# Reordering the last tile of a gated recurrence with FFN: gates 0 and 1 first, the FFN product of chunk 3 last, in token halves

**Profile.** The page is one execution under the profiler, slowest core; times in us unless marked ns, Lnnn a source line. Parts: engine busy times, 40 slices in busy tenths (PEclk is TensorE's granted clock), DMA queues, the critical chain, the costliest instruction groups (busy, mean ns, idle before and its releaser), DMA issues.

```text
span 716.5 us, 9954 instructions
## 1 busy us (share of the span) xinstructions
PE 708.1 (99%) x3194; PEld 588.8 (82%) x3194; DVE 531.4 (74%) x897; ACT 241.5 (34%) x405; POOL 25.4 (4%) x38
## 2 busy tenths in 40 slices
PE   8999999999999999999999999999999999999996
PEld 8888888888888888888888888888888888888875
DVE  6898677776768768686786777767687686867756
ACT  3643323323233342333333234232333423333231
POOL 5000000000000000000000000000000000000000
PEclk9999999999999999999999999999999999999999
DMA  8825416253251533406254162532516334061502
GB/s 261 181 89 114 121 28 136 73 123 112 57 119 59 136 99 89 112 34 150 84 117 118 25 139 70 121 113 55 120 59 135 99 87 112 36 149 26 117 2 61
DMA packets 117247, 70.49 MB, mean 98 GB/s; under 512 B 11504, under 2 KB 108272, under 8 KB 117232
## 3 DMA queue, kind: packets, MB, share of 16 engines
q1 hardware_dynamic: 115088, 68.59, 38.9%
q10 hardware_dynamic: 1984, 1.70, 0.8%
q0 software_dynamic: 160, 0.01, 0.0%
HBM read 37.77 MB, written 16.78 MB: 76 GB/s over the span
## 4 chain that ended last, share of the span: by engine, by line
PE 98%; DMA 1%; DVE 0%; ACT 0%; SPq 0%; issue 0%
PE pj L794 97%; DMA x_tok<-in_L_attn_x_dram 1%; PE tp L800 0%; PE tp L794 0%; PE pj L912 0%; DVE stats L506 0%; ACT gate L446 0%; DVE xn_q L514 0%; DVE yT L669 0%; DVE gate L666 0%; DVE y L671 0%; SPq L268 0%; PE tp L850 0%; DVE mean_rstd L508 0%; DVE var_eps L510 0%
## 5 line engine op out<-in xcount | busy, mean ns | idle before, releaser
L587 DVE SCALAR_TENSOR_TENSOR zh<-pj,bias,z 128x512 f32<-128x512 f32 x64 | 48.0, 750 | 104.2 <-PE pj L794 94.6
L403 ACT ACTIVATE z<-pj,bias 128x512 f32<-128x512 f32 x64 | 44.0, 687 | 233.5 <-PE pj L794 231.0
L794 PE MATMUL pj<-xT_hi,wz_hi 128*128 128x512 f32 (+1 forms) x260 | 100.4, 386 | 0.0
L794 PE MATMUL pj<-xT_hi,wz_lo 128*128 128x512 f32 (+1 forms) x260 | 100.3, 386 | 0.0
L794 PE MATMUL pj<-xT_lo,wz_hi 128*128 128x512 f32 (+1 forms) x260 | 100.3, 386 | 0.0
L794 PE MATMUL pj<-xT_hi,wh_hi 128*128 128x512 f32 (+1 forms) x260 | 100.3, 386 | 0.0
L794 PE MATMUL pj<-xT_hi,wh_lo 128*128 128x512 f32 (+1 forms) x260 | 100.3, 386 | 0.0
L794 PE MATMUL pj<-xT_lo,wh_hi 128*128 128x512 f32 (+1 forms) x260 | 100.3, 386 | 0.0
L794 PE MATMUL pj<-h_hi,wg_hi 128*128 128x512 f32 (+1 forms) x256 | 98.8, 386 | 0.0
L794 PE MATMUL pj<-h_hi,wg_lo 128*128 128x512 f32 (+1 forms) x256 | 98.7, 386 | 0.0
L794 PE MATMUL pj<-h_lo,wg_hi 128*128 128x512 f32 (+1 forms) x256 | 98.7, 386 | 0.0
(11 more groups left out here) (94 smaller groups left out, 1129.8 us busy)
## 6 DMA issues: line engine op xcount, KB each, us to landing
x_q<-in_L_attn_x_dram SPq DMA_DIRECT2D x64, 256.0 KB, 5.1
x_tok<-in_L_attn_x_dram SPq DMA_DIRECT2D x15, 1024.0 KB, 5.0
xn_q<-x_tok SPq DMA_DIRECT2D x240, 64.0 KB, 2.1
out_dram<-y SPq DMA_DIRECT2D x60, 256.0 KB, 4.3
gate<-in_L_attn_W_g_dram SPq DMA_DIRECT2D x4, 256.0 KB, 8.2
x_tok<-in_L_attn_x_dram SPq DMA_DIRECT2D x2, 256.0 KB, 4.0
x_tok<-in_L_attn_x_dram ACTq DMA_DIRECT2D x2, 256.0 KB, 4.3
hid<-in_L_ffn_Ws_dram SPq DMA_DIRECT2D x4, 128.0 KB, 5.8
```

Of the source, the lines that this page charges most:

```text
L403: act.activation(z[:, c % 2, :], u[:, :], ACT.Sigmoid, bias=bias[:, c:c + 1]).then_inc(z_a_ready, 1)
L587: dve.scalar_tensor_tensor(zh[:, c % 2, :], pj_bank(Z_H + 2 * c + 1)[:, :], bias[:, K + c:K + c + 1], z[:, c % 2, :], ALU.add, ALU.mult).t ...
L794: mm = pe.matmul(dst, st, mv, start=(i == 0 and j == 0), stop=end)
```

**Starting point.**

- median of 3 runs: 718.02 us (717.97 to 718.5)
- profiled execution, its own time: 718.36 us
- its span: 716.5 us
- PE busy: 708.1 us (99%)
- DVE busy: 531.4 us (74%)
- ACT busy: 241.5 us (34%)
- chain that ended last: PE 98%, DMA 1%

**Computes.**

```
xn   = layernorm(x)
z    = sigmoid(xn @ W_z + b_z);  ht = xn @ W_h + b_h
h[t] = (1 - z[t]) * h[t-1] + z[t] * ht[t]          # scan over the tokens
gate = sigmoid(h @ W_g + b_g)
ffn  = square(relu(xn @ W_s1)) @ W_s2
out  = x + gate * h + ffn
```

**Patch.** In the last tile, gate products 0 and 1 come first, then FFN 0, FFN 1, gate 2, FFN 2, gate 3 in two token halves, and FFN 3 in two token halves. VectorE transposes the x of chunk 3 once (x_by_feat), adds it to the gated halves, then adds the FFN halves and transposes the sums straight into y. SyncE stores chunks 0 to 2 in four transfers; of chunk 3, ScalarE's queue stores two of four quarters of the first half and three of four of the second.

```diff
-        yT = sb("yT", [P, 2, G, Q])
+        x_by_feat = sb("x_by_feat", [P, TOK])
...
-        GATE_LAST = [10, 14]
-        OUT_LAST = [11, 15, 12, 13]
-        HALVED = (2, 3)
+        GATE_LAST = [10, 11, 14, 16]
+        OUT_LAST = [12, 13, 15, 18]
...
-            early, late = slice(0, HALVED[0] * Q), slice(HALVED[0] * Q, P)
-            sp.wait_ge(y_ready, K * (NT - 1) + HALVED[0])
+            early, late = slice(0, (K - 1) * Q), slice((K - 1) * Q, P)
+            sp.wait_ge(y_ready, K * (NT - 1) + K - 1)
...
-                sp.wait_ge(y_ready, K * (NT - 1) + K + 2 * half)
+                sp.wait_ge(y_ready, K * (NT - 1) + K + half)
                 g = half_groups(half)
-                for q in range(2 if half else NQ):
+                for q in range(1 if half else 2):
...
-                for m in range(HALVED[0] if last else K):
+                for m in range(K - 1 if last else K):
...
+                    for half in range(2):
+                        act.wait_ge(products_done, PU * t + GATE_HALVES[half])
+                        act.activation(gate[:, K - 1, half_tokens(half)], gate_bank(half)[:, half_tokens(half)], ACT.Sigmoid,
+                                       bias=bias[:, 3 * K - 1:3 * K]).then_inc(gate_ready, 1)
+                    for half in range(2):
+                        act.wait_ge(y_ready, K * t + K + half)
+                        g = half_groups(half)
+                        for q in range(1 if half else 2, NQ):
+                            act.dma_start(out_quad[q, :, (NT - 1) * G:NT * G, feats(K - 1)][:, g, :],
+                                          y[q * Q:(q + 1) * Q, g, feats(K - 1)]).then_inc(y_stored, 16)
...
+                def turn_residual():
+                    m = K - 1
+                    dve.transpose(x_by_feat[:, :].rearrange("p (g r) -> p g r", r=Q), x_q[:, :, feats(m)]).then_inc(residual_turned, 1)
+                def gate_plus_residual(half):
+                    m, tok = K - 1, half_tokens(half)
+                    dve.wait_ge(gate_ready, K * t + K + half)
+                    dve.tensor_tensor(gate[:, m, tok], gate[:, m, tok], h[:, m, tok], ALU.mult).then_inc(gated_ready, 1)
+                    dve.wait_ge(gated_ready, K * t + K + half)
+                    dve.wait_ge(residual_turned, 1)
+                    dve.tensor_tensor(gate[:, m, tok], gate[:, m, tok], x_by_feat[:, tok], ALU.add).then_inc(residual_added, 1)
+                def plus_ffn_half(half):
+                    m, tok, g = K - 1, half_tokens(half), half_groups(half)
+                    dve.wait_ge(products_done, PU * t + OUT_HALVES[half])
+                    dve.wait_ge(residual_added, half + 1)
+                    dve.tensor_tensor(gate[:, m, tok], out_bank(half)[:, tok], gate[:, m, tok], ALU.add).then_inc(sum_ready, 1)
+                    dve.wait_ge(sum_ready, K * t + K + half)
+                    dve.transpose(y[:, g, feats(m)], gate[:, m, tok].rearrange("p (g r) -> p g r", r=Q)).then_inc(y_ready, 1)
...
-                    for m in range(HALVED[0]):
+                    for m in range(K - 1):
                         gated(m)
                         plus_ffn(m)
                         turn_y(m)
                         plus_x(m)
                         if m == 0:
-                            out_plus_x(2)
-                            out_plus_x(3)
-                    for half in range(2):
-                        for m in HALVED:
-                            turn_gated_half(m, half)
+                            turn_residual()
+                    gate_plus_residual(0)
+                    gate_plus_residual(1)
+                    plus_ffn_half(0)
+                    plus_ffn_half(1)
...
                     pe.wait_ge(zh_ready, K * t + 3)
+                    gate_product(1)
+                    pe.wait_ge(z_a_ready, 2 * (K * t + 3) + 2)
                     pe.wait_ge(hid_lo_ready, KF * t + KF)
                     out_product(0)
...
+                    pe.wait_ge(zh_ready, K * t + 4)
+                    out_product(1)
+                    pe.wait_ge(hid_ready, KF * t + 1)
+                    gate_product(2)
+                    pe.wait_ge(hid_ready, KF * t + 2)
                     out_product(2)
...
                     pe.wait_ge(gate_ready, K * t + 1)
...
+                    gate_product(3, gate_bank(0), half_tokens(0))
+                    gate_product(3, gate_bank(1), half_tokens(1))
+                    pe.wait_ge(gate_ready, K * t + 2)
+                    out_product(3, out_bank(0), half_tokens(0))
                     pe.wait_ge(bound_step, 5)
...
+                    out_product(3, out_bank(1), half_tokens(1))
```

More of the change, by code:

```diff
@@ L156, in minlstm_gated_moe_kernel @@
             sem(n) for n in ("sum_ready", "y_turned", "y_ready", "y_stored"))
-        out_turned, plus_x_ready = sem("out_turned"), sem("plus_x_ready")
+        residual_turned, residual_added = sem("residual_turned"), sem("residual_added")
         bound_step, dist_summed, flag_ready = sem("bound_step"), sem("dist_summed"), sem("flag_ready")
@@ L223, in feats @@
             return slice(m * Q, (m + 1) * Q)
-        LAST_HALVES = {(m, half): PU - 2 + 2 * half + i for half in range(2) for i, m in enumerate(HALVED)}
+        GATE_HALVES, OUT_HALVES = (PU - 1, PU), (PU + 1, PU + 2)
         def half_groups(half):
@@ L233, in half_tokens, with gate_bank, out_bank @@
             return slice(half * (TOK // 2), (half + 1) * (TOK // 2))
-        def last_bank(m, half):
-            return tp[m - HALVED[0]] if half else pj_bank(LAST_HALVES[m, 0])
+        def gate_bank(half):
+            return tp[1] if half else pj_bank(GATE_LAST[K - 1])
+        def out_bank(half):
+            return tp[0] if half else pj_bank(GATE_LAST[K - 1] + 1)
         block = ctx.enter_context(nc.Block())
@@ L652, in next_x @@
                             xT_lo_part(t + 1, k)
[L654 to L660, removed]
@@ L662, in turn_gated_half @@
-                def turn_gated_half(m, half):
-                    tok, g, n = half_tokens(half), half_groups(half), 2 * half + m - HALVED[0]
-                    dve.wait_ge(gate_ready, K * t + HALVED[0] + n + 1)
-                    dve.tensor_tensor(gate[:, m, tok], gate[:, m, tok], h[:, m, tok], ALU.mult).then_inc(gated_ready, 1)
[L667 to L671, removed]
+                def turn_residual():
+                    m = K - 1
+                    dve.transpose(x_by_feat[:, :].rearrange("p (g r) -> p g r", r=Q), x_q[:, :, feats(m)]).then_inc(residual_turned, 1)
@@ L859, in gate_product, with out_product @@
                           ).then_inc(products_done, 1)
-                def out_product(m):
+                def out_product(m, bank=None, tok=slice(0, TOK)):
+                    bank = bank or pj_bank((OUT_LAST if last else OUT)[m])
                     if first:
                         pe.wait_ge(w_ready["w2"], m + 1)
-                    three(pj_bank((OUT_LAST if last else OUT)[m])[:, :],
-                          [(columns(w2_hi, f, m), columns(w2_lo, f, m), hidT_hi[:, f, :], hidT_lo[:, f, :]) for f in range(KF)],
+                    three(bank[:, tok],
+                          [(columns(w2_hi, f, m), columns(w2_lo, f, m), hidT_hi[:, f, tok], hidT_lo[:, f, tok])
+                           for f in range(KF)],
                           ).then_inc(products_done, 1)
@@ L871, in one_tile @@
                     pe.wait_ge(zh_ready, K * t + 3)
+                    gate_product(1)
+                    pe.wait_ge(z_a_ready, 2 * (K * t + 3) + 2)
                     pe.wait_ge(hid_lo_ready, KF * t + KF)
                     out_product(0)
-                    pe.wait_ge(z_a_ready, 2 * (K * t + 3) + 2)
-                    out_product(2)
[L876 to L881, removed]
+                    pe.wait_ge(zh_ready, K * t + 4)
[3 more added lines that the diff above has]
+                    pe.wait_ge(hid_ready, KF * t + 2)
+                    out_product(2)
                     pe.wait_ge(gate_ready, K * t + 1)
-                    gate_product(2, last_bank(2, 0), half_tokens(0))
-                    pe.wait_ge(sum_ready, K * t + 1)
-                    gate_product(3, last_bank(3, 0), half_tokens(0))
+                    gate_product(3, gate_bank(0), half_tokens(0))
+                    gate_product(3, gate_bank(1), half_tokens(1))
+                    pe.wait_ge(gate_ready, K * t + 2)
+                    out_product(3, out_bank(0), half_tokens(0))
                     pe.wait_ge(bound_step, 5)
-                    gate_product(2, last_bank(2, 1), half_tokens(1))
-                    gate_product(3, last_bank(3, 1), half_tokens(1))
+                    out_product(3, out_bank(1), half_tokens(1))
                     return
@@ L918, in _ @@
             with pe.If(routed > 0):
-                pe.wait_ge(y_ready, K * NT + 2)
+                pe.wait_ge(y_ready, K * NT + 1)
                 pe.sem_inc(fb_y_done, 1)
```

**Outcome.** The edit hardly moved the run time (+0.21%).

The changed kernel took 719.83 us (median of 14 runs, 719.39 to 720.11), beside 718.30 us for the kernel before in 14 runs on the same chip: a ratio of 1.0021, 95% interval 1.0014 to 1.0028. It is slower by 1.5 us. The profiled execution took 719.83 us, with a span of 718.0 us.

The account below looks back on a forecast made before the run. TensorE was taken to set the pace almost to the end, then VectorE: 700.5 us plus 8.6 and 3.4 us gives 712.5 us, as before. With 0.3 us added for later stores, the forecast was 718.3 us, range 717.3 to 719.2.

Parts of the forecast that it names:

- TensorE's saving: Last tile: gate product 1 covers TensorE's short wait; TensorE ends about 0.3 us earlier, which alone would save about 1.3 us.
- VectorE takes the saving back: Last tile: VectorE starts its additions at about 700.5 us, not 698.02, and ends at 712.5 us, so TensorE's earlier end gains nothing.
- the 1.3 us that the shorter way behind TensorE could have saved: Behind the last product only an addition and a transpose remain; with TensorE's earlier end, about 1.3 us saved by that alone.
- the price of the later stores: Last tile's stores start later, chunks 0 to 2 near 709.2 us instead of 707.17; 0.3 us added.
- the 0.3 us that was added for them: Kernel's end: 0.3 us for more packets still under way when ScalarE's last issues end near 713.7 us.
- The rival named in the forecast: Last tile's stores, squeezed into 2 us less, queue up and the last lands 1.7 us later: 719.7 us; slower given 0.09.

**Why the prediction was wrong.**

The forecast was 718.3 us, a time within 0.2% of the kernel before, in a range from 717.3 to 719.2 us. The measured 719.83 us lies above it, and the change made the kernel 0.21% slower.

**The main cause.** The change has the first store of the last tile wait for chunk 2 as well as chunks 0 and 1, so that it starts at 709.08 us instead of 707.17 us, and less of the store work is done beside the computation. At 712 us, when the computation was all but done, 4.2 us of busy time of the DMA engines was left, against 1.9 us before. It is shown from both sides: with the first store alone held back to 709.36 us, the kernel before took 720.07 us beside 718.41 us. With chunks 0 and 1 stored together from 706.32 us on, and chunks 2 and 3 together in each half, the changed kernel took 718.27 us; with the same stores and the first held back to 709.18 us, 719.50 us, which is 1.23 us for the start of one store.

By which way the late start costs its time is open in part. The second issue of the late store took 1.38 us in the changed kernel, where the first and third took 0.33 and 0.49 us, and it took 1.38 to 1.78 us in all five traces in which the first store started after 709 us. From 709.4 to 710.8 us, during the stall, the DMA engines were busy for 0.52 of the time, so they were not full. Such a stall alone need not make this kernel slower: the kernel before had one of 1.42 us in its last stores, at 711.36 us, and took 718.36 us in that execution. How the 1.23 us divide between the stall and the work of the engines is not shown.

**Right: TensorE's saving.** It was said that gate 1 covers TensorE's wait for the split hidden rows and that its last product ends 0.3 us earlier, near 710.2 us. The trace has the last matmul starting at 709.85 us and lasting 0.28 us, so it ended at 710.13 us, 0.4 us earlier than the 710.54 us of before.

**Right: VectorE takes the saving back.** FFN product 0 comes one gate product later, and VectorE has 20 operations behind it. It was forecast to start on them at 700.5 us and end at 712.5 us. The trace has 700.41 us, after 2.67 us of idle time, and 712.25 us, and from 700.41 us on VectorE alone makes up the chain of waits. Before it was 712.44 us, so of the 1.3 us that the shorter way behind TensorE could have saved, 0.2 us was kept. With the early stores that gave 718.27 us, nothing of it could be measured in the time (ratio to before 0.9994, 0.9986 to 1.0003).

**Wrong: the price of the later stores.** Their times were forecast well: 709.2 us for the first store and 711.6 us for the first half of chunk 3, measured 709.08 and 711.46 us. But the 0.3 us that was added for them was too small, and that is the term that failed. From the end of VectorE's last operation to the end of the span it was 4.06 us before (712.44 to 716.5 us) and 5.75 us after (712.25 to 718.0 us), 1.7 us more. The start of the first store alone cost 1.23 us. Two readings led there. First, the issues were priced at 0.4 us, which is what ScalarE's two took before. While the engines were nearly full, at busy shares of 0.94 and 0.87, ScalarE's five issues took 3.75 us, 0.34 to 1.29 us each, and the last began at 714.76 us instead of the 713.3 us that follows from 0.4 us. The trace before already had dearer ones: SyncE's six issues of the halves took 4.07 us, 0.68 us each. Second, the work of the DMA engines was not summed: it comes to 5.1 us in the trace before, and what had been done by 712 us fell from 3.2 to 1.4 us. The rival named in the forecast, stores that queue behind one another with 719.7 us in all, was what happened; a slower kernel was given 0.09.

The Trainium skill says on the page "DMA: Bandwidth & Descriptors", section "Issuing engines are not separate DMA queues", that DMAs run on the same 16 engines whichever engine issues them, and that issuing from several saves only the time of issuing. The runs agree: with the store of chunk 3 shared out over the queues as before, two transfers on ScalarE's queue instead of five, the kernel took 719.82 us, where the changed kernel took 719.83 us. The Trainium skill adds there that the issue time is usually small beside the transfer. Here it was not: in the changed kernel an issue took 0.33 to 1.38 us, and a transfer landed about 3 us after its issue. With two of the four transfers of the first store issued by ScalarE's queue, the kernel took 718.99 us.

**Rows of 384 and 128 B.** The chunks are stored in these rows after the change, and in rows of 256 B before. They raised the engines' busy time from 5.1 to 5.6 us for the same bytes; in all traces it was 5.1 us with rows of 256 B, with the first store early or late, and 5.4 to 5.6 us with the others. With all rows 256 B and the first store as late, the time was 719.50 us (ratio 1.0003 to 1.0020), 0.3 us less than the changed kernel's 719.83 us (1.0014 to 1.0028). The intervals overlap, so a cost of the shape is likely but not settled.

**What to carry to other kernels.**

At the end of a kernel, sum the busy time that the last stores need on the DMA engines, and see how much of it is done when the computation ends; the chain of waits of this profile stopped at the last computing instruction and left out the 4 to 6 us behind it. A first store that starts as soon as half of the output is ready can be worth more than a shorter chain of computation: here 1.23 us for the store against the 0.2 us by which the computation ended earlier. When operations near the end are reordered, check for each store what it now waits for.

**What the runs showed of the hardware.**

- A block of instructions moved by a DMA engine went with a long issue on the queues. In the changed kernel it began to move at about 709.48 us and the issue at 709.45 us took 1.38 us; in the kernel before, at about 711.46 us, and the issue at 711.36 us took 1.42 us. With two queues issuing at that time, both took long (1.78 and 1.73 us) and ended within 0.01 us. With chunks 0 and 1 stored from 706.32 us on, the block moved at 710.5 us, between two stores, and no issue took over 0.74 us. That the load holds up the issues was read from the coincidence of these times and not tried by itself.
- Bytes per second fell with the row. The kernel after moved 213 GB/s at a DMA share of 0.94 from 712 to 714 us, mostly rows of 384 B, and 125 GB/s at 0.87 from 714 to 716 us, mostly rows of 128 B; rows of 256 B went at 174 GB/s and a share of 0.85 from 714 to 716 us, with the chunks stored in pairs and the first store late. By these rates (an estimate) halving the bytes of the last transfers did not halve the time that they took on the engines.
